# A transformer layer pair on eight cores: VectorE's jobs in the latent attention in a planned order, with two row buffers and earlier weight casts

### What is the reference?

```python
x = x + linear_attention(layernorm(x))         # 16 heads, elu(x)+1 features, then @ Wo
h = layernorm(x)                               # input of the second sub-layer
h2 = h + mla(rmsnorm(h, g1))                   # causal softmax, 16 heads of 64, latent 512
z = rmsnorm(h2, g2)
logits = z @ gate_w                            # 8 experts
top_v, top_i = top_k(logits, 2); gates = softmax(top_v)
moe = sum over the 2 chosen e of gates_e * (silu(z @ w1[e]) @ w2[e])   # 1024 -> 2048 -> 1024
return x + h2 + moe
```

### Which lines change?

Instead of a fixed list, a small model of the engines (a step of 0.97 us, an estimated duration for each kind of VectorE job) now yields TensorE's plan and VectorE's order together. A TensorE item may start once the jobs that it needs are done in the model plus 0.5 us; the parts that a step may take on average go from 1.42 to 1.6. Rows of odd tiles get scrF and rows of even tiles the second half of stg, so a tile's norm ahead of its output halves waits for the residual add and the z of the tile two before. The last five or so casts are issued at earlier steps, and expert 6 is cast after 1, 2 and 3. Behind the attention, the load of expert 7's first matrix moves from before the last square sum to behind the first SiLU of block 0, the last residual add waits for the last z, a dummy SiLU stands ahead of the blocks, and the wait for the output stores of buffer 3 moves from before the gathers to before the first scatter-add and VectorE's first token copy.

```diff
-CAST_ORDER = [0, 7, 1, 6, 2, 5, 3, 4]
+CAST_ORDER = [0, 7, 1, 2, 3, 6, 4, 5]
+    XS = [stg[:, 2048:4096].bitcast(F32), scrF]
-    RATE = 1.42
+    RATE = 1.6
+    STEP = 0.97
+    COST = {"heads": 0.95, "t": 0.75, "tl": 0.6, "y": 0.7, "zt": 0.75, "lg": 0.25, "choose": 2.8, "rank": 2.9,
+            "hot": 1.1, "tab": 0.75, "z": 1.75, "rows": 1.05}
+    MARGIN = 0.5
...
+        def may_start(it, now):
+            if it[0] == "yl" and any(p[0] != "yl" for p in pending):
+                return False
+            if any(p not in ended for p in after_items(it)):
+                return False
+            if any(p not in made or made[p] + MARGIN > now for p in after_jobs(it)):
+                return False
+            return len(ti) < 2 or ti[-2] in made
...
+            credit = min(credit + RATE, 3.0) if n < NSTEP - 9 else 8.0
...
-            if qt > 0:
-                v.wait_ge(sm["g_res"], qt)
-                v.wait_ge(sm["v_z"], qt)
-            v.tensor_scalar(out=scrF, in0=A4f[:, qt % 4, :], scalar1=mv2[:, 2 * qt:2 * qt + 1],
+            if qt >= 2:
+                v.wait_ge(sm["g_res"], qt - 1)
+                v.wait_ge(sm["v_z"], qt - 1)
+            v.tensor_scalar(out=XS[qt % 2], in0=A4f[:, qt % 4, :], scalar1=mv2[:, 2 * qt:2 * qt + 1],
...
-        for n in range(NSTEP):
-            for t, b in HEADS_AT.get(n, []):
-                heads_out(t, b)
-            for it in ending(n):
-                consume(it)
+        for kind, x, y in ORDER:
+            if kind == "heads":
+                heads_out(x, y)
+            elif kind == "rows":
+                rows_begin(x)
+            elif kind == "z":
+                expert_input(x)
+            elif kind == "choose":
+                choose(x)
...
-        a.wait_ge(sm["dCast7"], 32)
-        a.dma_start(out=W1R[1].rearrange("p (k n) -> p k n", n=ED),
-                    in_=wb1[7 * 128:8 * 128, :].rearrange("p (k n) -> p k n", n=ED)).then_inc(sm["dFirst3"], 16)
...
+        a.activation(out=sqJ[:, 0:1], in_=rs1[:, 0:1], func=AF.Silu)
         for i in range(NB):
             for n in range(4):
                 a.wait_ge(sm["t_hid"], 4 * i + n + 1)
                 a.activation(out=hidT[i % 2][:, n * 512:(n + 1) * 512], in_=QB[n], func=AF.Silu).then_inc(sm["a_silu"], 1)
+                if i == 0 and n == 0:
+                    a.wait_ge(sm["dCast7"], 32)
+                    a.dma_start(out=W1R[1].rearrange("p (k n) -> p k n", n=ED),
+                                in_=wb1[7 * 128:8 * 128, :].rearrange("p (k n) -> p k n", n=ED)).then_inc(sm["dFirst3"], 16)
...
+            if qt == NT - 1:
+                g.wait_ge(sm["v_z"], NT)
...
-        CASTS = {8: 9, 30: 10, 64: 11, 104: 12, 148: 13, 196: 14, 240: 15}
+        CASTS = {8: 9, 30: 10, 55: 11, 85: 12, 115: 13, 145: 14, 175: 15}
...
-            return 7 if SLOT[i] == 1 else min(BLOCK[i] + 1, NE)
+            return NE if SLOT[i] == 1 else min(BLOCK[i] + 1, NE)
...
-        for q in range(4):
+        for q in range(3):
             g.wait_ge(sm["dOut%d" % q], 16 * 4)
...
+            else:
+                g.wait_ge(sm["dOut3"], 16 * 4)
```

More of the change, by code:

```diff
@@ L244, in build @@
     PARTS = {"t": 2, "y": 8, "zt": 2, "lg": 1, "rank": 1, "tab": 2, "tl": 3, "yl": 6}
[L246 to L254, removed]
-        for t in range(NT - 1):
[L256 to L288, removed]
@@ L290, in build @@
-    RATE = 1.42
-    def tail_plan():
-        plan, ended = {}, {}
-        i, part, credit = 0, 0, 0.0
-        for n in range(NSTEP):
-            credit = min(credit + RATE, 3.0)
-            while i < len(TI) and credit >= 1.0 and (part > 0 or earliest(TI[i], ended) <= n):
-                plan[n] = plan.get(n, []) + [(TI[i], part)]
+    RATE = 1.6
+    STEP = 0.97
+    COST = {"heads": 0.95, "t": 0.75, "tl": 0.6, "y": 0.7, "zt": 0.75, "lg": 0.25, "choose": 2.8, "rank": 2.9,
+            "hot": 1.1, "tab": 0.75, "z": 1.75, "rows": 1.05}
@@ new lines, in build, with tail_schedule, after_items, after_jobs @@
+    MARGIN = 0.5
+    def tail_schedule():
+        ended, made, ti, plan, order = {}, {}, [], {}, []
+        pending = []
+        for t in range(NT - 1):
+            pending += [("t", t, 0), ("y", t, 0), ("y", t, 1), ("zt", t, 0), ("lg", t, 0)]
+        for g in range(4):
+            pending += [("rank", g, 0)] + [("tab", g, k) for k in range(len(GROUPS[g]))]
+        pending += [("tl", NT - 1, 0), ("yl", NT - 1, 0), ("yl", NT - 1, 1)]
+        def after_items(it):
+            kind, x, y = it
+            if kind == "t":
+                return [("y", x - 1, 1)] if x > 0 else []
+            if kind == "tl":
+                return [("y", x - 1, 1)]
+            if kind in ("y", "yl") and y == 1:
+                return [(kind, x, 0)]
+            if kind == "zt" and x > 0:
+                return [("lg", x - 1, 0)]
+            return []
+        def after_jobs(it):
+            kind, x, y = it
+            if kind == "t":
+                return [("heads", x, 2)]
+            if kind == "tl":
+                return [("heads", x, 1)]
+            if kind == "y":
+                return [("t", x, 0), ("rows", x, 0)]
+            if kind == "yl":
+                return [("tl", x, 0)]
+            if kind == "zt":
+                return [("z", x, 0)]
+            if kind == "lg":
+                return [("zt", x, 0)]
+            if kind == "rank":
+                return [("choose", x, 0)] + ([("hot", GROUPS[x - 1][-1], 1)] if x > 0 else [])
+            return [("hot", GROUPS[x][y], 1)]
+        ready = {("rows", 0, 0): 0.0, ("rows", 1, 0): 0.0}
+        free = 0.0
+        def finish(job, now):
+            made[job] = now
+            kind, x, y = job
+            if kind == "y" and y == 1:
+                ready[("z", x, 0)] = now + 3.6
+            elif kind == "z" and x + 2 < NT:
+                ready[("rows", x + 2, 0)] = max(now, made[("y", x, 1)] + 6.2)
+            elif kind == "lg" and x == GROUPS[GROUP_OF[x]][-1]:
+                ready[("choose", GROUP_OF[x], 0)] = now
+            elif kind == "rank":
+                if x == 0 or ("tab", x - 1, len(GROUPS[x - 1]) - 1) in made:
+                    ready[("hot", GROUPS[x][0], 0)] = now
+            elif kind == "hot" and y == 0:
+                ready[("hot", x, 1)] = now
+            elif kind == "tab":
+                if y + 1 < len(GROUPS[x]):
+                    ready[("hot", GROUPS[x][y + 1], 0)] = now
+                elif ("rank", x + 1, 0) in made:
+                    ready[("hot", GROUPS[x + 1][0], 0)] = now
+        def allowed(job):
+            kind, x, y = job
+            if kind == "choose" and x > 0:
+                return ("rank", x - 1, 0) in made
+            if kind == "z" and x >= 3:
+                return ("zt", x - 3, 0) in ended
+            if job in ti:
+                return ti.index(job) == 0 or ti[ti.index(job) - 1] in made
+            return True
+        def run_vector(until):
+            nonlocal free
+            while True:
+                can = [(0 if j[0] == "heads" else 1, r, j) for j, r in ready.items() if r <= max(free, 0.0) and allowed(j)]
+                if not can:
+                    later = [r for j, r in ready.items() if allowed(j) and r > free]
+                    if not later or min(later) >= until:
+                        return
+                    free = min(later)
+                    continue
+                if free >= until:
+                    return
+                job = min(can)[2]
+                del ready[job]
+                order.append(job)
+                free += COST[job[0]]
+                finish(job, free)
+        def may_start(it, now):
[6 more added lines that the diff above has]
+            return len(ti) < 2 or ti[-2] in made
+        part, current, credit = 0, None, 0.0
+        for n in range(NSTEP + 100):
+            now = n * STEP
+            run_vector(now)
+            credit = min(credit + RATE, 3.0) if n < NSTEP - 9 else 8.0
+            at = min(n, NSTEP - 1)
+            while credit >= 1.0:
+                if current is None:
+                    can = [it for it in pending if may_start(it, now)]
+                    if not can:
+                        break
+                    current = min(can, key=lambda it: max(made[p] for p in after_jobs(it)))
+                    pending.remove(current)
+                    ti.append(current)
+                plan[at] = plan.get(at, []) + [(current, part)]
@@ L300, in tail_plan @@
                 credit -= 1.0
                 part += 1
[L302 to L317, removed]
@@ L319, in build @@
-    SQUARE_AT = {min(ENDED[("y", t, 1)] + 4, NSTEP - 1): t for t in range(NT - 1)}
-    GATE_AT = {min(ENDED[("lg", GROUPS[g][-1], 0)] + 5, NSTEP - 1): g for g in range(4)}
+                if part == PARTS[current[0]]:
+                    ended[current] = n
+                    if current[0] == "yl":
+                        made[current] = now
+                    else:
```

(66 more changed lines are left out.)

### Where does the old version spend its time?

The page is one execution under the profiler, slowest core; times in us unless marked ns, Lnnn a source line. Parts: engine busy times, 40 slices in busy tenths (PEclk is TensorE's granted clock), DMA queues, the critical chain, the costliest instruction groups (busy, mean ns, idle before and its releaser), DMA issues.

```text
span 1547.6 us, 35039 instructions; the slowest of 8 cores (1512.7 to 1547.6 us)
## 1 busy us (share of the span) xinstructions
PE 1329.1 (86%) x14360; PEld 830.9 (54%) x14360; DVE 492.7 (32%) x1031; ACT 540.4 (35%) x671; POOL 335.1 (22%) x391
## 2 busy tenths in 40 slices
PE   2999978899997777777878729999999979996997
PEld 1445423444444545445545417677777756774775
DVE  3730476872243234435433641111111101110110
ACT  1742533221235667667678502111111111111111
POOL 2340100354000101111011022232332322322321
PEclk9999999999999899888899859999999989998998
DMA  9999999999999999996665994372473693379246
GB/s 208 207 118 110 125 110 110 188 191 112 140 152 111 123 146 145 156 155 107 127 95 112 192 321 130 85 233 53 80 243 61 156 343 81 55 234 291 44 106 193
DMA packets 66459, 230.11 MB, mean 149 GB/s; under 512 B 12992, under 2 KB 14016, under 8 KB 63872
## 3 DMA queue, kind: packets, MB, share of 16 engines
q0 software_dynamic: 53776, 172.55, 66.7%
q1 hardware_dynamic: 12240, 46.93, 9.7%
q10 hardware_dynamic: 288, 8.39, 1.7%
HBM read 520.39 MB, written 109.31 MB: 407 GB/s over the span
## 4 chain that ended last, share of the span: by engine, by line
PE 71%; DMA 10%; DVE 8%; issue 7%; ACT 3%; POOL 0%; DVEq 0%; POOLq 0%; ACTq 0%; SPq 0%
PE PO L695 16%; PE PSQ L677 14%; PE PSQ L360 7%; PE PO L533 6%; PE PSQ L513 5%; DMA accT<-wb,N 5%; PE PO L565 4%; PE PSQ L469 4%; PE PSQ L448 3%; DMA N<-wb,N 2%; PE PSQ L416 2%; PE PSQ L465 2%; PE PSQ L477 2%; PE PSQ L473 2%; DMA N<-aWk 1%
## 5 line engine op out<-in xcount | busy, mean ns | idle before, releaser
L1252 ACT ACTIVATE N<-PSQ 128x1024 bf16<-128x1024 f32 x272 | 267.8, 1027 | 121.8 <-PE PSQ L513 90.0
L1275 ACT ACTIVATE N<-PSQ 128x512 bf16<-128x512 f32 x156 | 93.1, 597 | 506.2 <-PE PSQ L677 506.2
L677 PE MATMUL PSQ<-A,accT 128*128 128x128 bf16 x2688 | 157.8, 222 | 5.2 <-DMA accT<-wb,N 4.2
L677 PEld LDWEIGHTS PSQ<-A,accT 128*128 128x128 bf16 x2688 | 156.0, 99 | 10.4 <-issue 5.9
L695 PE MATMUL PO<-accT,N 128*128 128x512 bf16 x672 | 148.4, 379 | 12.9 <-DMA accT<-wb,N 12.1
L513 PE MATMUL PSQ<-N 64*128 64x128 bf16 x2176 | 127.1, 234 | 31.9 <-issue 22.9
L533 PE MATMUL PO<-accT,N 128*128 128x66 bf16 x2176 | 125.8, 203 | 23.0 <-issue 21.9
L1149 DVE TENSOR_SCALAR N<-PO,N 128x512 f32<-128x512 f32 x78 | 55.0, 746 | 279.2 <-PE PO L695 279.2
L1504 POOL DMA_INDIRECT out<-N x39 | 63.2, 1621 | 353.3 <-DVE N L1149 316.7
L677 PE MATMUL PSQ<-A,N 128*128 128x128 bf16 x2304 | 133.2, 220 | 7.2 <-DMA N<-wb,N 7.2
L695 PE MATMUL PO<-N 128*128 128x512 bf16 x576 | 130.8, 386 | 9.8 <-DMA N<-wb,N 9.8
(11 more groups left out here) (248 smaller groups left out, 1616.6 us busy)
## 6 DMA issues: line engine op xcount, KB each, us to landing
wb<-w POOLq DMA_DIRECT2D x16, 4096.0 KB, 72.7
accT<-x SPq DMA_DIRECT2D x16, 512.0 KB, 10.8
out<-accT SPq DMA_DIRECT2D x16, 512.0 KB, 16.3
A<-out SPq DMA_DIRECT2D x16, 512.0 KB, 11.8
out<-A SPq DMA_DIRECT2D x16, 512.0 KB, 14.7
accT<-wb ACTq DMA_DIRECT2D x1, 4096.0 KB, 15.2
N<-wb ACTq DMA_DIRECT2D x1, 4096.0 KB, 28.8
accT<-wb SPq DMA_DIRECT2D x2, 2048.0 KB, 22.9
```

Of the source, the lines that this page charges most:

```text
L677: ins = pe.matmul(out=QB[n][:, m * 128:(m + 1) * 128], lhsT=W1R[s][:, u:u + 128], rhs=xT[i % 2][:, kc * 128:(kc + 1) * 128], start=(m == 0 ...
L1252: a.activation(out=PT[n % NP], in_=PSQ[:, (n % 2) * 1024:(n % 2) * 1024 + 1024], func=AF.Exp, scale=0.125).then_inc(sm["a_exp"], 1)
L1275: a.activation(out=hidT[i % 2][:, n * 512:(n + 1) * 512], in_=QB[n], func=AF.Silu).then_inc(sm["a_silu"], 1)
```

### How fast was the old version?

| what | value |
|---|---|
| time, median of 3 runs | 1552.26 us (1550.68 to 1556.51) |
| the profiled execution | 1549.16 us, span of its slowest core 1547.6 us |
| spans of the eight cores | 1512.7 to 1547.6 us |
| TensorE matmul busy | 1329.1 us (86%), mean granted clock 0.937 |
| VectorE, ScalarE, GpSimd busy | 492.7, 540.4, 335.1 us |
| chain that ended last | TensorE 71%, DMA 10%, VectorE 8%, no releaser seen ("issue") 7% |
| first and last exp of the attention | 477.8 and 878.1 us, 272 of them at 1027 ns |
| first gather of tokens issued, landed | 914.7 us, 923.5 us |
| longest waits for expert weights in the chain | 19.24, 19.08, 34.63, 31.85 us |

### What did the forecast say?

The prediction saw a chain of small handovers led by TensorE, under a clock below full speed. Savings of 11 (VectorE waits) + 1.7 (norm) + 4 (gather), about 17 us or 1.1%, gave 1535 us, range 1517 to 1553 us.

### Did it help?

Slower: a run takes 1.3% more time than it did.

The changed kernel takes 1573.91 us (median of 4 runs, 1566.29 to 1578.05), the kernel before on the same chip 1554.38 us. The ratio is 1.0128, with a 95% interval of 1.0068 to 1.0188. Ratios in this document compare the means of the fast runs alone: a run counts as slow when the cores of one die take longer at a lower granted clock, or when it lies more than 1.5% above the fastest of its kernel, as one of the four behind those 1554.38 us does (1625.76 us). The change makes the kernel about 1.3%, or 20 us, slower. The profiled execution took 1566.29 us, its spans 1517.7 to 1564.6 us; core 3 is the slowest in both profiles, so both are read there. The attention is the stretch from ScalarE's first exp to its last.

What follows compares the result with a forecast made beforehand.

Steps and rivals of the forecast that it cites:

- The casts' volume stays: Attention: the casts' volume and the other loads stay as they are; no time was counted for this in the sum.
- only a relief: Stretch before the first gather: the last cast leaves it, counted with expert 7's load as 4 us together.
- the outside chance: Attention: seven casts packed into 175 steps keep DMA engines full, costing over 17 us; slower by over 0.5%: 0.16.
- the 4 counted: First gather, 8.79 us: 4 us saved as the last cast and expert 7's 4 MB load leave its busy stretch.
- The prediction's own counter case: Packed casts fill the DMA engines and expert 7's later load delays block 3: near 1562 us; slower by over 0.5%: 0.16.
- 11 us off the 18.3 us of TensorE's waits for VectorE: First softmax step to first expert block: planned jobs and two buffers save about 11 of 18.3 us of waits.
- The give-back that the prediction allowed for: Rest of the 18.3 us: lost to the plan's 0.97 us steps (really nearer 1.5) and earlier router parts in TensorE's queue.
- that idle: TensorE's idle without a releaser, 22.9 and 21.9 us before score and value matmuls: VectorE's new order does nothing for it.
- The norm of tile 15: Behind the last step: 3.02 us beside GpSimd's residual add, now before it at the usual 1.3 us, 1.7 us off.

### Why was the prediction wrong?

The forecast was 1535 us, 1.1% faster; the kernel became 1.3% slower. The main cause is the packing of the weight casts, whose last five were issued earlier, all by step 175 of the 272: with the casts alone put back, the changed kernel takes 0.9998 (0.9953 to 1.0043) of the time before, against 1.0128 with them, and with the casts alone moved, the old kernel takes 1.0103 (1.0021 to 1.0185). The second cause is the late load of expert 7, 0.5% (the old kernel with it alone: 1.0050, 1.0003 to 1.0098) to 0.7% (the changed kernel without it: 1.0054 against 1.0128). The plan with its two buffers is a gain that these two eat up, of uncertain size. With load and casts put back, the kernel takes 0.9906 (0.9846 to 0.9966), but that rests on five of ten runs, and with four more, whose clocks are no lower, it is 0.997. Two other pairs that differ mainly in the plan give 0.995 (1.0054 / 1.0103 and 0.9998 / 1.0050). So it is worth 0.3 to 0.9%.

**"The casts' volume stays" was taken for "their price stays". This is the step that failed.** The prediction counted for the casts only a relief, because the last one, it said, still ran from 884 to 914 us, ahead of the first gather, and would leave that stretch; their packing it kept as the outside chance. That reading was wrong as well: on core 3 the last cast's packets end at 878 us, with the attention, and from 878 to 914 us GpSimd's queue, which carries the casts, has no packet at all. So the cast gave that stretch nothing back. And a cast does not cost the attention a fixed sum. While casts run, the DMA engines are full and the attention goes at a slower pace: from 844 to 868 us, on the mean of the cores, ScalarE did 15.9 us of work in 24 in the old kernel, with the engines 0.97 busy, and 22.7 us in the changed one, with 0.05. With six casts held back to the last steps, the attention took 342 us instead of 397. On core 3 of the old kernel the casts left gaps between 695 and 840 us; in the changed one they follow each other without a gap until 839 us. The volume within the attention is the same, 33.0 and 33.3 MB on the mean of the cores, yet packets of casts run for 342 us of it in the old kernel and for 363 us in the changed one, and the engines are 0.871 and 0.923 busy from 478 to 870 us. That is 20 us more of full engines (0.052 x 392), and by the two paces 20 x (1 - 15.9 / 22.7), an estimate of 6 us of attention lost. Measured were 8.7 to 10.8 us, by the three pairs of kernels that differ in the casts alone (401.4 and 392.7, 407.0 and 396.9, 401.1 and 390.3 us). Counted by steps, with the casts packed, 233 to 236 of the 272 steps run beside a cast instead of 219 to 224, and such a step takes 1.54 to 1.56 us instead of 1.51 to 1.53, where one without a cast takes 1.02 to 1.15. So the packing removed no load from the attention and made the same load last longer. Why the same bytes take longer when they are packed, no run shows.

**The attention's share is not all that the casts cost.** By the ratios their price is 1.0 to 1.5%, or 16 to 23 us (0.8%, or 13 us, at the least, if all runs with an undisturbed clock are taken), and the attention explains about 10. Of the rest, part shows in the expert blocks, though the casts had long landed. Each block ends with a scatter-add. From the second of these to the last, the kernels with packed casts take 5.0, 1.2 and 3.0 us more on the mean of the cores, by the same three pairs. On core 3, the two kernels with packed casts and the new plan took 587.7 and 589.7 us from the second scatter-add to the last, and the kernels with the old casts 576.9, 581.3, 578.5 and 583.2 us. In the first two, core 2 reached that scatter-add 1.8 and 4.7 us from core 3; in the other four they were 13 to 16 us apart. In the kernel with six casts at the end they were 0.6 us apart and core 3 took 608.5 us. The kernel with the casts moved alone fits too, 18.2 us apart and 575.9 us. Core 7 beside core 6 shows the like, 585.7 us at 1.6 us apart in the changed kernel and 565.3 us at 21.1 us apart with load and casts put back; the cores 0, 1, 4 and 5 show nothing of the kind. That cores in step want their weights at the same time and slow each other is the reading that fits; no run changed only the distance between the cores, so it is argued, not shown. The Trainium skill, in Trainium Architecture — The Big Picture, under What's actually on the chip, says that two neighbouring cores share one HBM stack; these numbers agree with it and do not prove it.

**The load of expert 7 was counted as a relief.** As forecast, the gather became faster: 3.45 us instead of 8.79, 5.3 us against the 4 counted. With the load alone put back it took 10.22 us, and the DMA engines were 1.00 busy without any cast; it took 9 to 11 us on all eight cores. So the gain is the load's, and the last cast, which had ended before, has no part in it. (With the casts alone moved in the old kernel, the gather took 4.80 us on core 3 and was shorter on two other cores, for a reason that stays open.) What the prediction left out is where the load goes. It was issued at 921.0 us, with another 4 MB load on its way since 916.7 us, and just ahead of the load of block 1, issued at 928.1 us. These are the rows of the three in the changed kernel (a stretch each, with the time from issue to landing):

```profile
L1625 SPq DMA_DIRECT2D N<-wb x1: 319/319/319, 916.7 to 916.7; - x1
...
DMA to landing us min/median/max: 24.9/24.9/24.9
...
L1351 ACTq DMA_DIRECT2D N<-wb x1: 326/326/326, 921.0 to 921.0; - x1
...
DMA to landing us min/median/max: 26.1/26.1/26.1
...
L1551 POOL DMA_INDIRECT accT<-wb,N x1: 1009/1009/1009, 928.1 to 928.1; - x1
...
DMA to landing us min/median/max: 19.5/19.5/19.5
```

The expert 7 load landed at 921.0 + 26.1 = 947.1 us, the load of block 1 at 947.6 us, right behind it. That load moves next to nothing: in the old kernel it was issued at 936.5 us, and from 940 to 945 us the DMA engines were 0.00 busy. The same kind of load for the next block, issued at 958.7 us, landed in 2.1 us. The wait came on all eight cores, 16.6 to 20.7 us, and with the load put back it came on none. Behind it, the granted clock was 0.50 (1.2 GHz) from 945 to 950 us and 0.65 in the next 5 us, and the hidden product of block 1 took 9.97 us instead of 7.15: 2.8 us more. From the first scatter-add to the second, core 3 took 30.73 us instead of 16.48. So +14.25 us stands against the gather's gain. The prediction's own counter case had this load delay block 3, whose weights it brings; it delayed block 1, whose weights it only stood in front of.

**11 us off the 18.3 us of TensorE's waits for VectorE.** The prediction let the new plan take these 11 us off the time. The waits went nearly completely, from 26.8 to 4.5 us on the mean of the cores. But the attention got shorter by only 4.2 us with the casts as before (396.9 to 392.7 us), and by 5.6 us with the casts packed (407.0 to 401.4 us). The give-back that the prediction allowed for was too small, and its reason was not the one named. Counted up to the last exp, with the casts as before, the waits for VectorE came down by 19 us (21.9 to 2.7), and 13 us came back as TensorE idle with no releaser (53.4 to 66.0). The prediction had said that the new order does nothing for that idle; it made it grow.

**The norm of tile 15**, a VectorE job on the way to the first gather, took 1.30 us instead of 3.02 once the residual add on GpSimd came behind it, 1.7 us as forecast.

Sum for core 3: the attention ended 1.2 us earlier, the first scatter-add came 8.35 us earlier (945.31 to 936.96 us), the second 5.9 us later, the last 16.6 us later (1538.73 to 1555.37 us). So on the core that sets the time, 14.25 us came in at block 1 and 10.7 us in the blocks behind it.

### What carries over to other kernels?

Background traffic has no fixed price: find out what the path does beside it and what it does without it, in two windows of one trace, and put the traffic where the path doesn't feel it, not where it is early. Read from the queue's own packets when a transfer ends, before you count on its leaving a stretch. Packing can make it last longer, too (342 us became 363 us here for the same bytes). A transfer moved out of one wait goes in front of another: list what is issued in the next 25 us behind its new place, small and skipped loads too. When a wait is taken away beside idle that has no releaser, count on that idle to take back most of it, and try each part of a bundled change alone, since here the gain of one part (0.3 to 0.9%) was hidden under the loss of two others.

### What did the runs show of the hardware?

**A load that has next to nothing to move can wait for the large ones.** With the expert 7 load in its old place, no core's chain waits for the first-matrix load of block 1, the casts packed or not (one core in one kernel apart, 8.34 us). In the three kernels with that load issued late, every core's chain waits, 14 to 21 us. In the changed kernel it landed 0.5 us behind the 4 MB load issued 7 us before it from another engine's queue. The Trainium skill, in DMA: Bandwidth & Descriptors, under Queues, rings and completion order, says that a transfer's semaphore increment is a strongly ordered write, which lands only after every earlier write of that DMA engine, across its queues. The trace agrees: the small load landed when the earlier one did, and not between its packets.

**TensorE's idle without a releaser follows the casts.** It was 53.4 us in the attention before and 14.7 us with six casts held back. In the trace, packets of 16 KB run on a queue that the profile's page calls "instruction", 118 in the span (1.93 MB), one about every 9 us in the attention. In the changed kernel, all of core 3's 23 pieces of such idle over 1.2 us end 1.0 to 1.5 us after the end of such a packet; in the old kernel all 20 do, after 1.1 to 1.7 us. On the mean of the eight cores, 50.4 of the 53.4 us in the old kernel and 68.8 of the 71.6 us in the changed one lie in pieces that end 0.75 to 1.75 us after such a packet, a stretch that covers only about 11% of the time. With six casts held back, no piece over 1.2 us ends after 560 us on any core, and the casts stop there (at 554 us on core 3), while the packets go on. That TensorE waits there for its next instructions, whose packets come late beside the casts' packets, is what these numbers strongly suggest; no run changed the instructions alone. It also fits the take-back, since a TensorE that waits less for VectorE needs its next instructions sooner. The Trainium skill, in Runtime: NRT & Kernel Launch, under Instruction fetch mechanics, calls the price of crossing a 16 KiB block of instructions "one DMA tail-bump, mostly hidden". If that reading is right, the measurement says otherwise while casts run: the idle pieces are up to 5.1 us long on core 3 and sum to 53 us and more; without most of the casts 14.7 us are left.

**The granted clock moves with the casts.** From 844 to 868 us it was 1.00 on core 3 without a cast and 0.83 with one; TensorE had more to do in the faster stretch (21.75 us of 24, against 17.05). Behind the 13.4 us in which TensorE stood idle for block 1 it was at 0.50. So part of what a cast costs may be paid through the clock; that was not separated.
